# How the entry check of a four-layer graph kernel is shared out among its stages

## The edit

Two constants of a table give the columns of each row that a stage loads and checks. The check of "b" covers 2304 columns in place of 2048, that of "c" 1280 in place of 1024, that of "d" 512 in place of 1024. The loads (`entries`, `several` on the DMA queue) and the checks (`check`, `several` on VectorE) take their bounds from the table, so the bursts of "d" cover 1536 and 1024 elements of a partition in place of 3072 and 2048. The number of instructions, and the order of them on each engine, stay.

```diff
-        CHECK = {"b": (0, N // 2), "c": (N // 2, 3 * N // 4), "d": (3 * N // 4, N)}
+        CHECK = {"b": (0, 9 * N // 16), "c": (9 * N // 16, 7 * N // 8), "d": (7 * N // 8, N)}
```

## The program it belongs to

```
e   = leaky_relu(x @ a1 + (x @ a2).T, 0.2)                    # layer 0, attention
U   = softmax(where(adj > 0, e, -9e15), axis=1)
x   = layernorm(x + f0(U @ x, U @ feat(U @ x)))
A   = adj + I                                                 # layer 1, GCN
d   = rsqrt(A.sum(1))
x   = layernorm(x + d[:, None] * A * d[None, :] @ (x @ W1) + b1)
h   = layernorm(relu(adj @ x @ Wg + bg)) * g + b              # layer 2
x   = layernorm(x + mamba(h))
w   = where(adj < 1, exp(-2 * (1/adj - 1)**2), 0)             # layer 3
x   = layernorm(x + w @ (x @ W3 + b3))
```

## The kernel as it stood

| | before |
|---|---|
| time, median of 3 | 1439.96 us (1439.92 to 1440.4) |
| profiled execution, its own time | 1439.93 us |
| span of its profile | 1437.3 us |
| mean granted TensorE clock | 0.958 |
| TensorE matmul busy | 1234.8 us (86%) |
| VectorE busy | 1210.2 us (84%) |
| ScalarE busy | 593.5 us (41%) |
| GpSimd busy | 507.4 us (35%) |
| L1723, the check, in stage "b" (128x2048) | 32 times, mean 2469 ns |
| L1723 in stages "c" and "d" (128x1024) | 54 times, mean 1225 ns |
| L1754, the tail in "b", first and last start | 383.0 and 614.1 us |
| L1789, the tail in "c", first and last start | 624.0 and 749.1 us |
| L1809, the tail in "d", first and last start | 759.0 and 923.9 us |

### Its profile

One profiled execution on the slowest core, in us unless ns is written; L12 is line 12 of the kernel. 1 busy time (PEld: TensorE's weight loads), 2 busy tenths in 40 slices (PEclk: granted clock), 3 DMA queues, 4 the chain that ended last, 5 costly groups with the idle time before them and its releaser, 6 DMA issues. The chain is left out here.

```text
span 1437.3 us, 27487 instructions
## 1 busy us (share of the span) xinstructions
PE 1234.8 (86%) x8473; PEld 873.4 (61%) x8473; DVE 1210.2 (84%) x2343; ACT 593.5 (41%) x953; POOL 507.4 (35%) x273
## 2 busy tenths in 40 slices
PE   6399989999799999989998986789779787977664
PEld 3288878888588888878886765533334243323222
DVE  6989979996888888867776664799999999999996
ACT  6645544554011111122221336346637735663432
POOL 0000000000562222211210000188867867886882
PEclk9699999999899999999999999999999999999898
DMA  8389998997578888768777755388968877896982
GB/s 270 110 284 357 351 349 289 355 346 275 207 268 296 291 293 293 272 215 262 261 264 268 245 179 183 109 279 282 310 218 285 298 253 259 281 307 221 300 299 76
DMA packets 99870, 379.59 MB, mean 264 GB/s; under 512 B 11852, under 2 KB 24918, under 8 KB 91606
## 3 DMA queue, kind: packets, MB, share of 16 engines
q1 hardware_dynamic: 95624, 376.72, 76.4%
q10 hardware_dynamic: 4176, 2.10, 0.5%
HBM read 342.56 MB, written 36.21 MB: 264 GB/s over the span
## 5 line engine op out<-in xcount | busy, mean ns | idle before, releaser
L632 POOL TENSOR_TENSOR s2T<-feat,adjt 128x1024 f32<-128x1024 f32 x128 | 386.7, 3022 | 273.4 <-DVE room L1734 174.7
L676 DVE TENSOR_TENSOR_SCAN y<-PS,state,s2T 128x1024 f32<-128x1024 f32 x128 | 299.6, 2341 | 8.6 <-ACT PS L554 8.1
L461 PE MATMUL PS<-mT,idf 128*128 128x512 f32 x350 | 171.4, 619 | 56.4 <-DVE mT L669 56.4
L554 ACT ACTIVATE PS<-y2b,Aneg 128x1024 f32<-128x1024 f32 (+1 forms) x128 | 141.8, 1115 | 157.7 <-DVE y L676 156.4
L1445 ACT ACTIVATE rstd<-mv,sc 128x1 f32<-128x1 f32 x96 | 28.3, 295 | 320.3 <-DVE mv L1729 320.3
L461 PEld LDWEIGHTS PS<-mT,idf 128*128 128x128 f32 x350 | 63.4, 193 | 159.7 <-DVE mT L669 97.6
L1233 PE MATMUL PS<-y,s1T 128*128 128x262 f16 x1024 | 135.8, 281 | 28.3 <-DVE y L1586 18.4
L1723 DVE SCALAR_TENSOR_TENSOR adjt<-adjt 128x1024 f32<-128x1024 f32 (+1 forms) x86 | 145.2, 1688 | 13.8 <-DVE room L1734 10.3
L1430 ACT ACTIVATE mT<-PS 128x1024 fp8e4<-128x1024 bf16 x128 | 124.3, 1024 | 23.0 <-PE PS L1219 22.6
L1339 POOL TENSOR_TENSOR feat<-feat,k 128x1024 f32<-128x1024 f32 x4 | 7.7, 1918 | 349.0 <-DVEq L1715 349.0
L1242 PE MATMUL PS<-y,s2T 128*128 128x262 f16 x1024 | 122.7, 276 | 5.1 <-DVE y L1586 5.1
(11 more groups left out here) (243 smaller groups left out, 1839.9 us busy)
## 6 DMA issues: line engine op xcount, KB each, us to landing
adjt<-scratch_bc SPq DMA_DIRECT2D x256, 512.0 KB, 4.7
adjt<-in_adj_dram SPq DMA_DIRECT2D x32, 2048.0 KB, 10.5
adjt<-in_adj_dram SPq DMA_DIRECT2D x34, 1024.0 KB, 5.2
mT<-scratch_mT SPq DMA_DIRECT2D x64, 512.0 KB, 4.5
adjt<-in_adj_dram SPq DMA_DIRECT2D x54, 512.0 KB, 4.8
scratch_mT<-mT SPq DMA_DIRECT2D x32, 512.0 KB, 10.7
scratch_s1T<-s1T SPq DMA_DIRECT2D x32, 512.0 KB, 9.1
s1T<-scratch_s1T SPq DMA_DIRECT2D x32, 512.0 KB, 3.7
```

Of the source, the lines that this page charges most:

```text
L461: ins = p.matmul(PS[:, sums_at(h) + b, :], idf[:], hC[i % NHC][:, b * BANK:(b + 1) * BANK], start=False, stop=(n == DS - 1))
L554: s.activation(decay(i), half(dt4, a, h), ACT.Exp, scale=Aneg[:, h, n:n + 1]).then_inc(S["m_dA"], 1)
L632: g.tensor_tensor(dBu[:, i % 2, :], half(dtu4, a, h), BC[:, i % NB, 0, :], ALU.mult).then_inc(S["m_dBu"], 1)
L676: v.tensor_tensor_scan(hh[:, i % 4, :], decay(i), dBu[:, i % 2, :], state[:, i:i + 1], ALU.mult, ALU.add).then_inc(S["m_h"], 1)
```

## Timing with the edit

Slower: a run takes 0.72% more time than it did.

The kernel became slower: 1451.16 us after (median of 4 runs, 1450.15 to 1452.19) against 1440.18 us before (1439.92 to 1440.63), a ratio of 1.0072 with a 95% interval of 1.0057 to 1.0088, or 11.0 us (8.2 to 12.7).

The account below looks back on a forecast made before the run. Work is moved, none removed, and counts where VectorE's sequence sets the pace. The sum 1440 + 8 + 4 - 6.5 gave about 1446 us; the prediction was 1445 us, range 1435 to 1454 us.

Parts of the forecast that it names:

- "b": Stage b: TensorE and VectorE nearly even, so about half of the 9 us of added check shows, say 4 us.
- "c": Stage c: VectorE's sequence sets the pace, so nearly all of the added check shows as time, about 8 us.
- "d": Stage d: much of the removed VectorE work doesn't set the pace; 6 to 7 us come back.
- The term that was mis-sized: Stage d, tiles without VectorE's wait for ScalarE's copy: TensorE caps the gain at about 0.35 us in some 16 tiles.
- The rival that was named: TensorE paces "b", added columns free; "d" returns 14 us against 8 lost in "c": 1434 us; faster by over 0.2%: 0.24.

## Afterwards

### Why the prediction was right in its direction, and where its sizes were off

The forecast was 1445 us, slower, with a range of 1435 to 1454; the kernel took 1451.16 us against 1440.18. The main cause is as forecast: the change puts 256 columns more, about 0.27 us of VectorE work, into each of 32 tiles of "b" and of "c", two stages that VectorE's sequence paces, and takes 17 us of VectorE work out of "d", where the work of TensorE and ScalarE lets little of it come back as time. Measured one by one, the larger check in "b" alone costs 7.4 us, in "c" alone 7.3 us, and the smaller one in "d" alone gives 3.7 us: 11.0 us together, the measured 11.0, with about 2 us of uncertainty in each part. The forecast had 8, 4 and 6.5 us for the three. "b" and "d" were missed in the same direction, so the two errors add up to the 6 us between 1445 and 1451, and the wide range held them.

**"c": right.** The forecast said that VectorE paces it, and 8 us; with this part alone the kernel took 1448.16 us against 1440.85, 7.3 us more. The steady period of a tile went from 4.03 to 4.29 us for a check that grew from 1225 to 1492 ns. The lengths of this operation (a scalar_tensor_tensor with two fp32 reads) agree with the Trainium skill, "VectorE: DVE Perf Modes", the section on the TRN2 errata, which gives an fp32 tensor_tensor add of N elements as (N + 151) cycles at 0.96 GHz: 1224 ns for 1024 and 1491 ns for 1280. In "b" the measured lengths are above it: 2469 ns on average for 2048 columns, where it gives 2291.

**"b": the step that failed.** The forecast called the two engines nearly even and let half of 9 us show, 4 us; it was 7.4 us. Its reading was that TensorE had no idle time and VectorE only 83% of busy time. But a TensorE without idle time didn't mean one that sets the pace: its transpose already waited for the normalised tile, 0.17 us in the tile that the forecast looked at and 0.9 us over 25 tiles, and the tile's period, 7.37 us, lay above the 7.24 us that TensorE takes when the check has 1792 columns. VectorE's idle share is made of the short gaps of a dependent chain, and the longer check didn't fill them: they were 30.5 us in 25 tiles before and after. What was added to the chain was paid for: the period went to 7.61 us, and the transpose waited in 19 of 25 tiles, 6.0 us in all.

**"d": right in kind, overvalued.** The forecast had 6 to 7 us come back of some 18; 3.7 us did with that part alone (0.9970, 0.9955 to 0.9985), and 5.2 us of the stage's length in the whole change, 1.0 of which is a step that ran at a lower granted clock in the kernel before. The term that was mis-sized is 0.35 us for each of 16 tiles: it counted the tiles in which VectorE didn't wait, and left out that much of what the tiles ahead of a block of the scan's matmuls gain is lost again at the block. There VectorE waited 5.19 us for ScalarE's copy of the next product in place of 2.38, and four tiles with a block took 21.28 us in place of 22.06, with 3.7 us less VectorE work. With only 128 columns the stage took 160.3 us from first to last tail, as with 512 (160.1), though one step of it ran 1.7 us longer at a lower clock: little is left to gain from the check there. The forecast named TensorE as what caps the gain; in part it is ScalarE, whose own work of the scan holds up its copy of a product (in one tile VectorE waits 5.58 us for it with 128 columns).

**The loads: not in the forecast, and free.** Loading 256 columns more in "b" and "c" without checking them took 1441.28 us against 1440.85 (1.0002, 0.9991 to 1.0012), though the DMA engines were then busy 91% of "b".

**The rival that was named**, "b" for nothing and 14 us back from "d", asked for TensorE as the pace of "b" and VectorE as that of "d". "b" was the other way round, and of the 17 us that left VectorE in "d" 3.7 came back.

The profile of the whole change has 1.6 us more behind the last tail of "d" (515.0 against 513.4 us), in the scan, whose code is the same. It need not be owed to the change: the same stretch took 515.0 us in the execution profiled with 256 columns fewer in "b" and "c" too. The stretch in the kernels before and after:

```profile
923.85:1437.30 513.45, 395.22 (x939) 162.81 (x939) 485.67 (x517) 263.71 (x260) 386.73 (x128) 0.96 0.77 259
932.65:1447.60 514.95, 400.46 (x939) 165.24 (x939) 485.50 (x517) 263.82 (x260) 387.24 (x128) 0.95 0.77 258
```

The same 939 matmuls were busy 400.5 us at a granted clock of 0.95 and 395.2 us at 0.96, while the busy times of VectorE, ScalarE and GpSimd stayed within 0.6 us. With 512 columns in "d" alone they were busy 393.9 us, and the stretch took 512.8. So it goes with the clock that an execution was granted; no run here set that clock.

### What to carry to other kernels

When work can be moved between stages, price each stage by the period of a tile against the time that each engine needs for it, not by busy shares: an engine at 83% whose gaps all lie inside a dependent chain can be full, and one at 100% may be waiting by a tenth of a microsecond in some of the tiles. Compare, too, the granted clock of the stretches before a microsecond or two is put down to the change. Around such a balance the price is lopsided, here 14.7 us for 256 columns more in each of two stages against 6.3 us for 256 fewer. And a stage with large blocks on another engine gives back little of what is taken from the chain beside them, as the block absorbs the lead.

### What the runs showed of the hardware that wasn't expected

GpSimd's small operations can take as long as the VectorE operation beside them. One addition of 128x128 (L1361) in the kernel before, beside the 1.22 us operation on the masks and beside none:

```profile
503.07 1.44 POOL L1361 TENSOR_TENSOR xs<-room,b1row 128x128 f32 x1 [0.50 <-DVE room L1734]
504.12 2.54 DVE L1723 SCALAR_TENSOR_TENSOR adjt<-adjt 128x2048 f32<-128x2048 f32 x1
...
510.32 0.45 POOL L1361 TENSOR_TENSOR xs<-room,b1row 128x128 f32 x1 [0.36 <-DVE room L1734]
510.77 1.23 DVE L1695 TENSOR_TENSOR s2T<-mT,s1T 128x1024 int32<-128x1024 int32 x1 [0.71 <-PE PS L1268]
511.91 2.28 DVE L1723 SCALAR_TENSOR_TENSOR adjt<-adjt 128x2048 f32<-128x2048 f32 x1
```

and with 1792 columns in "b", beside the check:

```profile
495.07 2.23 DVE L1723 SCALAR_TENSOR_TENSOR adjt<-adjt 128x1792 f32<-128x1792 f32 x1
495.38 2.23 POOL L1361 TENSOR_TENSOR xs<-room,b1row 128x128 f32 x1
```

The same addition took 0.45, 1.44 and 2.23 us. In the steady stretch of "b" GpSimd's busy time stood at 48.5 us before and 53.7 us after for the same 75 operations, and at 87.6 us with 1792 columns (184 us of it). It seems to go the other way as well. The check that began at 504.12 us, while the addition was still running, took 2.54 us, and that of 511.91 us, with the addition done, 2.28 us; in the steady stretch of "b" the two lengths alternate nearly throughout, and the same 128x2048 shape takes 2292 ns in "d", where GpSimd does nothing. And VectorE's operation on the masks (L1695) began at 510.77 us, when GpSimd's addition of 510.32 us ended, 0.71 us after the normalisation and not 0.17; but it also needs a product of TensorE, to which the view puts this wait, so this row alone doesn't show which. The Trainium skill, "SBUF — State Buffer", the section on who interferes with whom, says that a VectorE instruction with two SBUF inputs contends with a GpSimd instruction that reads SBUF, and that the one that issues first blocks the other; the lengths in these rows agree. So GpSimd's busy time is no measure of its work here. No kernel took this coupling away; by the alternating lengths it may cost a tile of "b" about 0.13 us on average, an estimate from 2.54 and 2.28 us.
